# Moving the scaling of one tile from GpSimd to ScalarE, into the middle of its slot

**Profiler page.** One profiled execution on the slowest core, in us unless ns is written; L12 is line 12 of the kernel. 1 busy time (PEld: TensorE's weight loads), 2 busy tenths in 40 slices (PEclk: granted clock), 3 DMA queues, 4 the chain that ended last, 5 costly groups with the idle time before them and its releaser, 6 DMA issues.

```text
span 508.7 us, 9571 instructions
## 1 busy us (share of the span) xinstructions
PE 453.5 (89%) x3355; PEld 407.5 (80%) x3397; DVE 380.3 (75%) x1066; ACT 319.6 (63%) x494; POOL 301.4 (59%) x254
## 2 busy tenths in 40 slices
PE   1797798689999999999999999999999999969673
PEld 0586687579888889898998889988988899969572
DVE  5354354569669996898969987899689975898892
ACT  3346464656578665886588656866688656756532
POOL 4255254437667686657767667758665864654350
PEclk9999899979999999999999999999999999998798
DMA  8657287456545773456634776547664372101011
GB/s 242 156 128 183 63 208 145 116 85 152 132 118 124 131 191 75 124 125 156 177 91 106 157 166 114 122 120 195 95 125 126 104 144 23 23 11 32 0 43 46
DMA packets 94644, 59.46 MB, mean 117 GB/s; under 512 B 69888, under 2 KB 86400, under 8 KB 94592
## 3 DMA queue, kind: packets, MB, share of 16 engines
q1 hardware_dynamic: 94592, 58.80, 50.3%
HBM read 37.82 MB, written 4.19 MB: 83 GB/s over the span
## 4 chain that ended last, share of the span: by engine, by line
PE 41%; issue 27%; DVE 16%; POOL 9%; ACT 4%; DMA 2%; SPq 0%; DVEq 0%; POOLq 0%
PE ps_agg L991 12%; PE ps_turn L940 8%; PE ps_mask L980 5%; PE ps_mix L980 5%; POOL hw_scaled L416 4%; DVE n L683 3%; PE ps_score L964 2%; PE ps_score L962 2%; PE ps_score L963 2%; POOL rstd L396 2%; DVE x L672 2%; PE ps_score L967 2%; DVE ah_lo L612 2%; PE ps_turn L1009 2%; DMA x_sb<-in_x_dram 2%
## 5 line engine op out<-in xcount | busy, mean ns | idle before, releaser
L391 POOL TENSOR_SCALAR no_edge<-adj_in 128x1024 bf16<-128x1024 int32 x64 | 75.5, 1180 | 131.9 <-ACT z L475 130.7
L991 PE MATMUL ps_agg<-hw_scaled,n 128*128 128x128 f32 x1024 | 129.5, 282 | 14.9 <-POOL hw_scaled L416 10.8
L991 PEld LDWEIGHTS ps_agg<-hw_scaled,n 128*128 128x128 f32 x1024 | 123.3, 197 | 17.2 <-issue 12.1
L662 DVE CUSTOM_DVE_ANT_0 z<-ps_score,z 128x1024 f32<-128x1024 f32 x57 | 69.5, 1219 | 71.5 <-issue 70.8
L416 POOL TENSOR_SCALAR hw_scaled<-hw,rinv 128x128 f32<-128x128 f32 x64 | 96.6, 1509 | 23.2 <-DVE rinv L703 22.1
L487 ACT ACTIVATE n<-n,low 128x1024 f32<-128x1024 f32 x64 | 73.6, 1150 | 47.9 <-DVE low L694 47.0
L475 ACT ACTIVATE z<-ps_score 128x1024 f32<-128x1024 f32 x57 | 58.5, 1026 | 57.2 <-PE ps_score L967 57.2
L694 DVE CUSTOM_DVE_ANT_0 n<-mask_t,n 128x1024 f32<-128x1024 bf16 x64 | 94.0, 1469 | 0.0
L406 POOL TENSOR_SCALAR z<-z,top 128x1024 f32<-128x1024 f32 x64 | 75.3, 1177 | 19.3 <-DVE top L662 18.2
L683 DVE SCALAR_TENSOR_TENSOR n<-s,s,s_fifth 128x1024 f32<-128x1024 f32 x64 | 85.1, 1330 | 1.2 <-issue 1.2
L481 ACT ACTIVATE prob_t<-ps_turn 128x1024 f32<-128x1024 f32 x64 | 65.3, 1020 | 23.9 <-PE ps_turn L940 23.9
(11 more groups left out here) (93 smaller groups left out, 523.3 us busy)
## 6 DMA issues: line engine op xcount, KB each, us to landing
adj_in<-in_adj_dram SPq DMA_DIRECT2D x64, 512.0 KB, 3.8
out_dram<-elu_sum SPq DMA_DIRECT2D x16, 256.0 KB, 3.4
x_sb<-in_x_dram SPq DMA_DIRECT2D x7, 512.0 KB, 5.1
mask_t<-no_edge SPq DMA_TRANSPOSE x64, 4.4
x_sb<-in_x_dram SPq DMA_DIRECT2D x2, 256.0 KB, 3.0
a_rel<-in_L_gnn_a_dram SPq DMA_DIRECT2D x4, 0.5 KB, 4.2
w_wide<-in_L_gnn_W_dram SPq DMA_DIRECT2D x1, 64.0 KB, 5.4
a_pair<-in_L_gnn_a_dram SPq DMA_DIRECT2D x2, 0.5 KB, 5.0
```

The lines of the kernel that those rows point to most:

```text
L391: pool.tensor_scalar(no_edge[m % EDGE_RING][:, :], adj_in[m % ADJ_RING][:, :], -1.0, FAR, ALU.add, ALU.mult).then_inc(mask_ready, 1)
L662: nc.vector.tensor_tensor_reduce(out=z[m % Z_RING][:, :], in0=scores_bank(m)[:, :], in1=z[m % Z_RING][:, :], scale=1.0, scalar=-3e38, op0= ...
L991: ins = nc.tensor.matmul(ps_agg[:, c * P:(c + 1) * P], n1[v % N1_RING][:, c * P:(c + 1) * P], hw_scaled[v % 4][:, :], start=(u == 0 and c ...
```

**Starting point.**

| what | value |
|---|---|
| time, median of 3 runs | 512.23 us (510.84 to 513.15) |
| the profiled execution | 510.55 us, span 508.7 us |
| PE busy | 453.5 us, 89% of the span |
| DVE busy | 380.3 us, 75% |
| ACT busy | 319.6 us, 63% |
| POOL busy | 301.4 us, 59% |
| granted TensorE clock, mean | 0.976 of full speed |
| PE busy between 250 and 400 us | 147.97 of 150 us |
| PE busy between 470 and 509 us | 22.26 of 39 us |

**Computes.**

```python
h = jnp.maximum(_layernorm(x, axis=-1), 0.0)
h = jnp.einsum('bnf,fo->bno', h, W)              # hW
s1 = h @ a1
s2 = h @ a2
e = jax.nn.leaky_relu(s1[:, :, None] + s2[:, None, :], negative_slope=ALPHA)
att = jnp.where(adj > 0, e, jnp.float32(NEG_BIG))
att = jax.nn.softmax(att, axis=1)                # over i, the rows
h_prime = jnp.einsum('bij,bjo->bio', att, h)
x = x + jax.nn.elu(h_prime)
```

**Change tried.** The function that scales hW goes from POOL's program to ACT's, where it is called between relu of the scores and the exponential of the turned block. It waits for the same reciprocal and for the same buffer; the waits for hW itself fall away, since ACT has copied hW from PSUM before, in its own order.

```diff
@@ pool @@
-            def scale_hw(v):
-                b, u = divmod(v, T)
-                pool.wait_ge(rinv1_ready, v + 1)
-                after(pool, agg_done, 2 * (v - 3))
-                if u == 0:
-                    pool.wait_ge(turn_taken, TAKEN["hw", b])
-                    pool.wait_ge(hw_tail_taken, b + 1)
-                pool.tensor_scalar(hw_scaled[v % 4][:, :], hw[b % 2][:, u, 0:D], rinv1[:, v % 2:v % 2 + 1], None,
-                                   ALU.mult).then_inc(scaled_ready, 1)
...
                 for m in score_tiles(n):
                     below_top(m)
-                if 0 <= n - LAG - 1 < G:
-                    scale_hw(n - LAG - 1)
@@ act @@
+            def scale_hw(v):
+                b, u = divmod(v, T)
+                act.wait_ge(rinv1_ready, v + 1)
+                after(act, agg_done, 2 * (v - 3))
+                nc.scalar.activation(hw_scaled[v % 4][:, :], hw[b % 2][:, u, 0:D], ACT.Copy,
+                                     scale=rinv1[:, v % 2:v % 2 + 1]).then_inc(scaled_ready, 1)
...
                 else:
                     for m in score_tiles(n):
                         relu0(m)
+                    if 0 <= v - 1 < G:
+                        scale_hw(v - 1)
                     if n <= G:
                         exp0(n - 1)
```

**Predicted.** TensorE was taken to bound the kernel while both layers run, and the chain of VectorE, ScalarE and GpSimd after the last scores. 512.2 - 2.8 + 1.5 = 510.9 us, 8 times in 10 between 508.0 and 514.5.

**After the run.** The edit hardly moved the run time (-0.45%).

| | time, us | ratio to the kernel before, 95% interval |
|---|---|---|
| before | 512.29 (median of 20) | |
| the change | 509.62 (median of 20) | 0.9955 [0.9936, 0.9973] |

The account below looks back on a forecast made before the run.

Parts of the forecast that it names:

- The long wait behind the last scores: After the last scores, the 4.03 us wait shrinks; aggregation starts about 2.4 us earlier, about half kept: 1.2 us less.
- The last tile: After the last scores, VectorE and the exponential pace later tiles; their shorter waits bring only some 0.5 us.
- Two graph boundaries: Where a graph begins, scaling held the aggregation for 0.55 us; two such places give 1.1 us less.
- ScalarE's delay of the exponential: Added scaling, about 0.41 us, delays the turned block's exponential; 0.06 us in about 25 slots without a turn: 1.5 us more.
- The way to a slower end: Scaling waits for a late reciprocal, overruns the margin by 0.15 us in all 50 both-layer slots: 517 us; slower chance 0.18.
- GpSimd's 96.6 us of work: GpSimd work removed over all tiles, 1509 ns per tile; TensorE waits for it only 10.8 us in all.

**Why the prediction held, and which of its terms did not.**

The main cause of the measured gain is TensorE's clock behind the last scores. Before the change TensorE stood idle for 4.03 us, waiting for GpSimd to scale tile 50; then its granted clock was 0.57 between 457 and 461 us, and the aggregation took 3.49 us instead of 2.02, with everything for the last graph behind it. After the change the wait was 1.67 us and the clock stayed at 1.00, and from tile 54 to tile 56 VectorE's first sums came 1.41 us closer together. The proof is the kernel before with 14 useless products in that wait: GpSimd still did all the scaling, the aggregation started no earlier, and the time fell from 511.78 to 509.50 us (ratio 0.9959), as with the change (0.9955); the same sums came 1.42 us closer together. Of TensorE's two levels, 1.00 is 2.4 GHz, and 0.57 over 4 us is a stretch mostly at 1.2 GHz. The Trainium skill, "TensorE: Matmul & The Clock Gate", section "What's actually happening", has it that "the default state is throttled, and activity releases the throttle"; by that rule filling the wait should do as well as shortening it, and the traces agree: from tile 50 to tile 63 it is 44.37 us with the products added, and 44.40 with ScalarE scaling only the last 14 tiles, against 45.78 before.

The times of the single executions say the same. Of 65 executions of the kernel before, run beside the six others, 40 had a mean granted clock of 0.975 or less, and 24 had 0.976 or 0.977; those 24 took 509.72 to 511.42 us. Of the change's 20, none was below 0.977; the 8 at 0.977 or 0.978 took 510.26 to 511.30 us, and the 12 above had a median of 508.80. So at about the same clock the change is not faster, and its gain in the median goes with the clock. With the useless products the 11 executions behind the ratio had 0.980 to 0.984.

The forecast was 510.9 us, 1.3 us less than before, between 508.0 and 514.5, most likely within 0.5%. Measured were 509.62 us, 2.3 to 2.7 us less. The direction and the range held; the sum was about half of what came. That it came so near is partly luck, since the clock, the main cause, was no term of it. Term by term:

- *The long wait behind the last scores, 1.2 us.* The place was right, and the size nearly so, by luck: with ScalarE scaling only there, tiles 50 to 63 took 1.38 us less (44.40 for 45.78). The mechanism was wrong, and this is the step that failed. The prediction let the aggregation start 2.4 us earlier and had the other engines keep half. In one execution where ScalarE scaled tile 50 alone, the aggregation started 2.5 us earlier and nothing was gained, because the next aggregation, behind a wait of 0.33 us, took 3.65 us. What was to be gained was the slow aggregation itself, 3.49 us for 2.02. The prediction quoted that row for its wait alone and put nothing down for its length.
- *The last tile, 0.5 us.* From the start of VectorE's first sum of tile 63 to the end of its last operation of 128x512 it was 9.68 us before (503.11 - 493.43) and 9.34 us after (503.48 - 494.14): 0.34 us.
- *Two graph boundaries, 1.1 us.* There are three: in the trace of before TensorE's aggregation waited 0.55 us for GpSimd at 185.81, 296.51 and 407.57 us. With the scaling on ScalarE but behind the exponential, VectorE's sums came 0.77, 0.78 and 0.79 us closer together at them, so the boundaries were worth 2.3 us, twice the term; tiles 8 to 50 as a whole took 1.86 us less (287.80 for 289.66). With what the delay of the exponential costs in the same slots they came to nothing: with ScalarE scaling only up to the last scores, ahead of the exponential, the time was 511.56 us, 0.9998 of before [0.9975, 1.0021].
- *ScalarE's delay of the exponential, 1.5 us, as 0.06 us in 25 plain slots.* This step failed in its place. Plain slots cost nothing: 21.51 us before and 21.52 after, from tile 46 to tile 49. The price was paid where VectorE's reciprocal came late and ScalarE stood with the exponential queued behind: a turn held 0.43 us at 300.09 us, and 0.79 us in the last slot with scores. With the scaling moved behind the exponential, tiles 8 to 63 took 1.75 us less than with the change, so the total was close to the 1.5 charged, again by luck. By the median that kernel was 0.93 us faster (508.69 us), but its ratio to the kernel before, 0.9932 [0.9906, 0.9959], overlaps the change's, so the price is shown in the trace and not in the time.
- *The way to a slower end, 517 us, by a late reciprocal in every slot.* It is the right mechanism, at a few slots instead of 50.

GpSimd's 96.6 us of work was no term of the sum, rightly: with the change and the old scaling put back as work that nobody waits for (98.3 us), the time was 509.82 us.

What stays open: in the two profiled executions VectorE's first sums come 1.49 us closer together from tile 8 to tile 63, and 0.34 us are gained behind, 1.8 us in all, short of the measured 2.3 to 2.7. The pair is one execution each, and not alike: the one before had 0.976 of the clock and took 510.55 us, less than its median, and the one after had 0.977 and took 511.01 us, more than its median. The clock falls at other times in other executions: with ScalarE scaling tile 50 alone the median gained 1.8 us and the profiled execution nothing. Where it fell in the executions that were not profiled, and how the rest is spread, was not settled.

**What to carry to other kernels.**

Before a wait of the bounding engine is priced by its length, look at how long the first operation behind it takes: here 2.4 us of wait mattered less than the 1.5 us by which the aggregation behind it was slow, and useless matmuls in the gap bought the same as the change. Compare single traces between marks inside the program, since two executions can differ by 2.4 us before the change acts, and put the mean granted clock of each beside them. In an engine's fixed order, put an operation with a late input behind the one that others wait for; here that place was worth 1.75 us in the trace.

**What the runs showed of the hardware.**

The granted clock does not fall at a fixed place. With idle times of 1.67 and 1.47 us ahead of two TensorE operations, the clock stayed at 1.00 from 457 to 461 us with the change. In the execution with ScalarE scaling tile 50 alone the same two waits stood 2.2 us earlier, a third of 0.33 us followed, and the clock was 0.88 there and 0.86 from 461 to 470. Whether the third wait or the moment decided is not shown. The columns are stretch and length, busy us (instructions) of PE, PEld, DVE, ACT and POOL, granted clock, DMA share and GB/s.

```profile
457.00:461.00 4.00, 2.21 (x14) 1.97 (x14) 3.99 (x9) 3.10 (x7) 1.70 (x2) 0.88 0.42 131
461.00:470.00 9.00, 9.00 (x73) 9.00 (x72) 6.97 (x17) 5.96 (x11) 4.56 (x3) 0.86 0.01 2
```

GpSimd's scaling of 128x128 took 1.52 us beside VectorE's masked minimum and 0.60 us without it (0.60 or 0.61 us in 4 of the 64 tiles before); ScalarE's took about 0.40 us each time, 385 to 413 ns. In the timeline of the kernel before, at the end:

```profile
494.91 1.22 DVE L694 CUSTOM_DVE_ANT_0 n<-mask_t,n 128x1024 f32<-128x1024 bf16 x1
...
495.08 1.52 POOL L416 TENSOR_SCALAR hw_scaled<-hw,rinv 128x128 f32<-128x128 f32 x1 [1.10 <-DVE rinv L703]
...
497.70 0.60 POOL L416 TENSOR_SCALAR hw_scaled<-hw,rinv 128x128 f32<-128x128 f32 x1 [1.10 <-DVE rinv L703]
```

The first scaling begins 0.17 us behind VectorE's operation and ends 0.47 us behind its end; the last has no such neighbour. The Trainium skill, "SBUF — State Buffer", section "SBUF: two separate sides", calls the port pair that the two engines share an exclusive lock, held for the whole instruction of whichever starts first, where VectorE's has two SBUF inputs and GpSimd's reads SBUF. The trace agrees, 1.52 us against 0.60.
